# Transposes and bias products placed between a pair's two groups, x asked for one pair later, and a narrower rule for shared weights

## The diff under test

- Matrices: a batch's matrix is now taken from an earlier batch only if that batch stands in an earlier group; one that repeats only within its group is loaded for each.
- x: pair 1 is asked for by SyncE behind the first four matrices (it was asked for by ScalarE's queue at the start), pair 2 behind matrix 11 and so on: one pair ahead in place of two. The ring of transposed x has two places instead of three.
- TensorE: the four bias gathers (two for each call) all come before the first products; the transposes of pair m+1, and at every other pair four bias products, stand between the two groups of pair m.
- The copies into the ring, still of three groups, run two groups ahead up to group 9 and then three ahead.

The diff without its renamed declarations:

```diff
@@ -18,7 +18,8 @@
     GROUPS = B // G
     PAIRS = GROUPS // 2
     W_RING = 3
-    XT_RING = 3
+    XT_RING = 2
+    LANDED = GROUPS // 2
     OUT_BANKS = 6
     IN_FLIGHT = 16
     DIRECT = 2 * G
...
@@ -46,15 +47,15 @@
             return ctx.enter_context(nc.semaphore(name))
 
         w_sb = sb("w_sb", [P, B * MATRIX], f32)
-        w_ring = sb("w_ring", [P, W_RING, G, E, H], f32)
+        w_ring = sb("w_ring", [P, W_RING, G, MATRIX], f32)
         x_sb = sb("x_sb", [P, GROUPS, J, D], f32)
         xt_sb = sb("xt_sb", [P, XT_RING, 2, J, E, P], f32)
         ids_row = sb("ids_row", [1, DIRECT], i32)
         ids_all = sb("ids_all", [C, B], i32)
         ids_diagonal = sb("ids_diagonal", [B, B], f32)
         ids_col = sb("ids_col", [B, 1], f32)
-        after = sb("after", [B, B], f32)
-        not_before = sb("not_before", [B, B], f32)
+        ahead = sb("ahead", [B, GROUPS, G], f32)
+        may_serve = sb("may_serve", [B, B], f32)
         same = sb("same", [B, B], bf16)
         exponent = sb("exponent", [B, 1], i32)
         weight = sb("weight", [B, 1], i32)
...
@@ -141,10 +142,9 @@
             bank = g if g < GROUPS - 1 else g + j
             return out_ps[bank % OUT_BANKS][:, j]
 
-        def matrix(g, b):
-            if g < OWN:
-                return w_sb[:, (g * G + b) * MATRIX:(g * G + b + 1) * MATRIX]
-            return w_ring[:, g % W_RING, b].rearrange("p e h -> p (e h)")
+        def matrix(n):
+            g, b = divmod(n, G)
+            return w_sb[:, n * MATRIX:(n + 1) * MATRIX] if g < OWN else w_ring[:, g % W_RING, b]
 
         def copy_weights(eng, copy, mine, g):
             if g == OWN:
...
@@ -157,7 +157,7 @@
             for b in range(G):
                 eng.wait_ge(w_loaded[g * G + b], 16)
                 if b % 2 == mine:
-                    copy(matrix(g, b), slot(slots[b // 2])).then_inc(w_copied[mine], 1)
+                    copy(matrix(g * G + b), slot(slots[b // 2])).then_inc(w_copied[mine], 1)
 
         @block.sync
         def _(sp):
...
@@ -174,7 +174,8 @@
                 ids = values(sp, ids_row[0:1, g * G:(g + 1) * G], C - 1)
                 for b in range(G):
                     load_matrix(g * G + b, ids[b] * (D * H))
-            load_x(sp, 2)
+                if g == 0:
+                    load_x(sp, 1)
             sp.wait_ge(source_made, 1)
             for start, end in ((DIRECT, 16), (16, 32), (32, 48), (48, 64)):
                 sources = values(sp, source_row[0:1, start:end], C * ABSENT)
...
@@ -183,8 +184,8 @@
                         sp.wait_ge(bias_split, BANDS)
                     load_matrix(n, sources[n - start], bounds_check="skip_entire_dma")
                     m, at = divmod(n, 2 * G)
-                    if at == G - 1 and m + 2 < PAIRS:
-                        load_x(sp, m + 2)
+                    if at == G - 1 and m + 1 < PAIRS:
+                        load_x(sp, m + 1)
 
             for m in range(PAIRS - 1):
                 sp.wait_ge(added, 2 * m + 2)
...
@@ -201,7 +202,6 @@
             for g in range(2):
                 act.dma_start(x_sb[:, g].rearrange("p j d -> p (j d)"), x_dram[:, g]).then_inc(x_head_loaded[g], 16)
             act.dma_start(table[:, :], bias).then_inc(table_loaded, 16)
-            load_x(act, 1)
 
             def copy(dst, src):
                 return nc.scalar.activation(dst, src, ACT.Copy)
...
@@ -213,13 +213,13 @@
                 copy(xt_sb[:, m % XT_RING].rearrange("p g j e s -> p (g j e s)"), xt_ps[:].rearrange("p g j e s -> p (g j e s)")).then_inc(xt_ready, 1)
 
             copy_transposes(0)
-            copy_transposes(1)
-            for m in range(PAIRS):
-                for g in (2 * m + 2, 2 * m + 3):
-                    if g < GROUPS:
-                        copy_weights(act, copy, 0, g)
-                if m + 2 < PAIRS:
-                    copy_transposes(m + 2)
+            placed = OWN
+            for m in range(PAIRS - 1):
+                copy_transposes(m + 1)
+                until = 2 * m + (4 if 2 * m < LANDED else 5)
+                for g in range(placed, min(until, GROUPS)):
+                    copy_weights(act, copy, 0, g)
+                placed = until
 
         @block.gpsimd
         def _(pool):
...
@@ -227,7 +227,8 @@
                 return nc.gpsimd.iota(out, pattern=[[step, columns]], base=base, channel_multiplier=multiplier,
                                       allow_small_or_imprecise_dtypes=True)
 
-            count(after[:], B, 1, -1).then_inc(after_made, 1)
+            nc.gpsimd.iota(ahead[:], pattern=[[G, GROUPS], [0, G]], base=0, channel_multiplier=-1,
+                           allow_small_or_imprecise_dtypes=True).then_inc(ahead_made, 1)
             count(exponent[:], 1, 0, -2, TOP).then_inc(exponent_made, 1)
             count(off_diagonal[:], P, -1, 1).then_inc(off_diagonal_made, 1)
             count(category[:], 1, 0, 1).then_inc(category_made, 1)
...
@@ -238,8 +239,6 @@
         @block.vector
         def _(dve):
             nc.vector.memset(counters[:], 0.0).then_inc(counters_step, 1)
-            dve.wait_ge(after_made, 1)
-            nc.vector.tensor_scalar(not_before[:], after[:], 0.0, None, ALU.is_ge).then_inc(not_before_made, 1)
             dve.wait_ge(exponent_made, 1)
             nc.vector.tensor_scalar(weight[:], exponent[:], 23, None, ALU.logical_shift_left).then_inc(counters_step, 1)
             dve.wait_ge(counters_step, 2)
...
@@ -247,6 +246,10 @@
             nc.vector.tensor_copy(counters[:, 32:33], weight[:].bitcast(f32)).then_inc(counters_step, 1)
             dve.wait_ge(off_diagonal_made, 1)
             nc.vector.tensor_scalar(ident[:], off_diagonal[:], 0.0, None, ALU.is_equal).then_inc(ident_made, 1)
+            dve.wait_ge(ahead_made, 1)
+            dve.wait_ge(ident_made, 1)
+            nc.vector.scalar_tensor_tensor(out=may_serve[:], in0=ahead[:].rearrange("p g b -> p (g b)"), scalar=1.0, in1=ident[0:B, 0:B],
+                                           op0=ALU.is_ge, op1=ALU.add).then_inc(may_serve_made, 1)
             dve.wait_ge(row_made, 1)
             nc.vector.tensor_scalar(row_in_tile[:], row[:], P // TILES - 1, None, ALU.bitwise_and).then_inc(row_step, 1)
             nc.vector.tensor_scalar(row_in_part[:], row[:], HALVES * G - 1, None, ALU.bitwise_and).then_inc(row_step, 1)
...
@@ -257,13 +260,13 @@
             nc.vector.tensor_tensor(batch_here[:], batch_row[:], row_in_part[:].to_broadcast([P, HALVES * G]), ALU.is_equal).then_inc(row_step, 1)
             dve.wait_ge(row_step, 3)
             nc.vector.tensor_copy(own_rows[:], batch_here[:].unsqueeze(2).to_broadcast([P, HALVES * G, M])).then_inc(own_rows_made, 1)
-            dve.wait_ge(not_before_made, 1)
+            dve.wait_ge(may_serve_made, 1)
             dve.wait_ge(ids_loaded, 16)
             dve.wait_ge(ident_made, 1)
             nc.vector.tensor_tensor_reduce(out=ids_diagonal[:], in0=ids_all[0:B, :], in1=ident[0:B, 0:B], scale=1.0, scalar=0.0,
                                            op0=ALU.mult, op1=ALU.add, accum_out=ids_col[:]).then_inc(ids_col_made, 1)
             dve.wait_ge(ids_col_made, 1)
-            nc.vector.scalar_tensor_tensor(out=same[:], in0=ids_all[0:B, :], scalar=ids_col[:, 0:1], in1=not_before[:],
+            nc.vector.scalar_tensor_tensor(out=same[:], in0=ids_all[0:B, :], scalar=ids_col[:, 0:1], in1=may_serve[:],
                                            op0=ALU.is_equal, op1=ALU.mult).then_inc(same_made, 1)
             nc.vector.tensor_scalar(base_row[:], ids_all[0:1, :], float(D * H), -float(ABSENT), ALU.mult, ALU.add).then_inc(base_made, 1)
             dve.wait_ge(base_made, 1)
...
@@ -305,13 +308,15 @@
                         dve.wait_ge(multiplied, GROUPS + j)
                         nc.vector.tensor_tensor(x_sb[:, g, j], rows_ps(g, j), x_sb[:, g, j], ALU.add).then_inc(added, 1)
 
-            split_bias(0)
+            for n in range(BANDS):
+                split_bias(n)
+            placed = OWN
             for g in range(GROUPS):
                 add_x(g)
-                if g + 2 < GROUPS:
-                    copy_weights(dve, nc.vector.tensor_copy, 1, g + 2)
-                if g == 1:
-                    split_bias(1)
+                until = g + (3 if g < LANDED else 4)
+                for to_place in range(placed, min(until, GROUPS)):
+                    copy_weights(dve, nc.vector.tensor_copy, 1, to_place)
+                placed = until
 
         @block.tensor
         def _(pe):
...
@@ -327,21 +332,26 @@
                             made = nc.tensor.transpose(xt_ps[:, half, j, e, :], x_sb[:, 2 * m + half, j, e::E], ident[:])
                     made.then_inc(transposed, 1)
 
-            def own_bias(g, first):
+            def own_bias(g, first=True):
                 band, half, tile = g * G // BAND, g // TILES % HALVES, g % TILES
                 rows = slice(tile * P // TILES, (tile + 1) * P // TILES)
                 if g >= OUT_BANKS:
```

(60 more changed lines are left out.)

## The computation

```
x: (64, 64, 256) f32, ids: (64,) in 0..63, W: (64, 256, 256) f32, b: (64, 256) f32
out = x + einsum('bsd,bdh->bsh', x, W[ids]) + b[ids][:, None, :]
```

## Where the time went without the edit

| | |
|---|---|
| time, median of 3 | 59.8 us (59.62 to 59.8) |
| profiled execution: its own time / its span | 60.16 us / 58.4 us |
| busy, share of the span: TensorE, VectorE, ScalarE | 79%, 49%, 43% |
| DMA | 19.34 MB, mean 331 GB/s |
| loads of matrices | 64 of 256 KB asked for, median 7.2 us to landing (skipped ones counted) |
| loads of x | 2 of 256 KB, 7 of 512 KB |
| chain that ended last | TensorE 47%, DMA 17%, SyncE's queue 14% |

### One profiled run, no edit

How to read it: one execution, slowest core, us unless ns; L and a number is a source line. 1 busy time by engine, 2 the same in 40 slices (tenths; PEclk the granted TensorE clock), 3 DMA queues, 4 the chain that set the end, 5 groups by cost and what they waited for, 6 DMA issues and landing times.

```text
span 58.4 us, 1758 instructions
## 1 busy us (share of the span) xinstructions
PE 45.9 (79%) x598; PEld 28.4 (49%) x598; DVE 28.6 (49%) x78; ACT 25.4 (43%) x37; POOL 1.2 (2%) x11
## 2 busy tenths in 40 slices
PE   0004999999989139999999999999999987699300
PEld 0004748454736026376566657557656636277000
DVE  2606828000471279681586385288341845766300
ACT  0080060700804089459349824993857625610000
POOL 5200000000000000000000000000000000000000
PEclk9999999999999995589999999999999999999999
DMA  0789999999999999999999999998899999627730
GB/s 0 187 234 319 368 380 401 404 392 389 382 396 380 389 387 385 389 386 386 387 400 373 390 387 387 390 389 289 327 393 399 404 397 394 237 94 286 259 107 4
DMA packets 10603, 19.34 MB, mean 331 GB/s; under 512 B 1058, under 2 KB 1378, under 8 KB 10594
## 3 DMA queue, kind: packets, MB, share of 16 engines
q1 hardware_dynamic: 9954, 18.11, 84.3%
q10 hardware_dynamic: 640, 1.11, 6.2%
HBM read 21.05 MB, written 4.19 MB: 432 GB/s over the span
## 4 chain that ended last, share of the span: by engine, by line
PE 47%; DMA 17%; SPq 14%; issue 7%; ACT 4%; ACTq 4%; DVE 1%
PE out_ps L355 36%; DMA w_sb<-in_L_cond_W 15%; SPq L170 10%; PE xt_ps L327 9%; ACTq L129 3%; SPq L129 2%; ACT w_ring L207 2%; DMA ids_row<-in_itok_B 2%; ACT xt_sb L207 2%; SPq L137 1%; PE out_ps L340 1%; DVE x_sb L306 1%; ACTq L207 0%; ACTq L158 0%
## 5 line engine op out<-in xcount | busy, mean ns | idle before, releaser
L355 PE MATMUL out_ps<-w_ring,xt_sb 128*32 128x256 f32 x448 | 27.3, 394 | 3.5 <-ACT w_ring L207 2.7
L207 ACT ACTIVATE w_ring<-w_sb 128x512 f32 x28 | 16.7, 625 | 15.9 <-DMA w_sb<-in_L_cond_W 10.5
L355 PEld LDWEIGHTS out_ps<-w_ring,xt_sb 128*32 128x32 f32 x448 | 15.3, 112 | 13.5 <-issue 6.4
L302 DVE TENSOR_TENSOR x_sb<-out_ps,x_sb 128x512 f32<-128x512 f32 x15 | 10.3, 689 | 11.9 <-PE out_ps L355 7.2
L160 DVE COPY w_ring<-w_sb 128x512 f32 x28 | 11.0, 425 | 8.8 <-DMA w_sb<-in_L_cond_W 3.5
L327 PE MATMUL xt_ps<-ident,x_sb 128*128 128x128 f32 x64 | 11.5, 334 | 0.1
L327 PEld LDWEIGHTS xt_ps<-ident,x_sb 128*128 128x128 f32 x64 | 9.6, 212 | 3.5 <-issue 3.4
L207 ACT ACTIVATE xt_sb<-xt_ps 128x1024 f32<-128x1024 f32 x8 | 8.1, 1018 | 7.1 <-PE xt_ps L327 5.4
L355 PE MATMUL out_ps<-w_sb,xt_sb 128*32 128x256 f32 x64 | 4.3, 428 | 0.0
L370 PE MATMUL out_ps<-same,counters 64*33 64x64 bf16 x1 | 0.2, 206 | 5.1 <-DVE same L266 5.1
L355 PEld LDWEIGHTS out_ps<-w_sb,xt_sb 128*32 128x32 f32 x64 | 2.1, 124 | 2.0 <-issue 1.2
(11 more groups left out here) (33 smaller groups left out, 7.2 us busy)
## 6 DMA issues: line engine op xcount, KB each, us to landing
w_sb<-in_L_cond_W SPq DMA_DIRECT2D x64, 256.0 KB, 7.2
out<-x_sb SPq DMA_DIRECT2D x7, 512.0 KB, 6.1
x_sb<-in_x SPq DMA_DIRECT2D x6, 512.0 KB, 8.4
x_sb<-in_x ACTq DMA_DIRECT2D x2, 256.0 KB, 2.8
x_sb<-in_x ACTq DMA_DIRECT2D x1, 512.0 KB, 5.2
out<-x_sb SPq DMA_DIRECT2D x1, 256.0 KB, 2.0
out<-x_sb SPq DMA_DIRECT2D x2, 128.0 KB, 2.4
table<-in_L_cond_b ACTq DMA_DIRECT2D x1, 64.0 KB, 3.6
```

The lines of the kernel that those rows point to most:

```text
L207: return nc.scalar.activation(dst, src, ACT.Copy)
L302: nc.vector.tensor_tensor(x_sb[:, g], out_ps[g % OUT_BANKS][:], x_sb[:, g], ALU.add).then_inc(added, 1)
L355: made = nc.tensor.matmul(rows_ps(g, j)[b * M:(b + 1) * M], xt_sb[:, g // 2 % XT_RING, g % 2, j, e, b * M:(b + 1) * M], matrix(g, b)[:, e ...
```

## Expected

It took late weights before group 3, with a slowed clock after, and lagging ring copies at the end as the bounds. Gains of 2.0 and 1.0 us less 0.8 us gave 59.8 - 3.0 + 0.8 = 57.6 us, range 56.0 to 59.2.

## On the chip

New time over old: 0.968, so faster.

The changed kernel takes 57.78 us (median of 4, 57.28 to 57.92) against 59.71 us (median of 4, 59.13 to 59.8) beside it: ratio 0.968, 95% interval 0.960 to 0.977. In a second series the ratio is 0.966 (0.954 to 0.978). The profiled executions took 60.16 and 57.92 us, each the longest on record in its series. The profiled span fell from 58.4 to 56.1 us; 19.34 MB are moved as before.

What follows compares the result with a forecast made beforehand.

Steps and rivals of the forecast that it cites:

- Earlier landings: Nearly every matrix: x asked for one pair later leaves 512 KB fewer ahead, so matrices land 1.35 us earlier at 387 GB/s.
- Group 3 to start at 20.0 us, group 9 near 36.0 us: TensorE: group 3 starts at 20.0 instead of 21.4 us, group 9 near 36.0 instead of about 38.0 us, gaining 2.0 us.
- Full clock in place of the half-rate stretch: Group 3 on TensorE: its 32 products run at full clock, avoiding 3.23 us against about 1.8 us, a 1.4 us loss.
- The copies three groups ahead: Ring copies from group 12 on: running three groups ahead takes away TensorE's last 1.0 us of idle.
- One matrix loaded again within a group of four: Matrix loads: one matrix that repeats only within its own group is loaded again, costing 0.68 us.
- ScalarE's order may take back a little in the tail: Tail: ScalarE does transposes first, then groups 13 and 14, which may cost a little; no separate size given.
- The strongest way to be slower: Several in-group repeats give TensorE shorter waits where its clock falls again, 1.4 us each: 60.3 us; slower given 0.09.
- the order on TensorE: Inside the pair: transposes and four bias products give TensorE some 1.5 us of other work where it waited for group 3.

## Afterwards

### Why the prediction was right

The time was forecast at 57.6 us and came out at 57.78 us; the direction and most of the mechanism held, and the closeness of the number is partly luck, as the terms below show. The main cause of the gain is that TensorE waits less for its matrices, and two parts of the change make it: 512 KB of x fewer stand ahead of nearly every matrix, and at the end the copies into the ring run three groups ahead instead of two. TensorE's waits fell from 3.6 to 1.8 us, its busy time from 45.9 to 45.5 us, and the last add came 2.03 us sooner. These two parts alone, in the old order of TensorE, took 57.87 us against 59.41 us for the kernel before beside them, a ratio of 0.977 (0.967 to 0.988); the whole change gave 0.966 in the same series. With x put back to two pairs ahead, the changed kernel took 58.63 us (ratio to the kernel before 0.998, 0.987 to 1.009), with the copies put back to two ahead 58.32 us (0.994, 0.985 to 1.004). By the ratios either step back loses nearly the whole gain; by the medians it loses 0.9 and 0.5 us of 1.9 us. The changed kernel did not run beside these two, so how the gain divides between x and the copies stays open.

- **Earlier landings, priced at 1.35 us from 512 KB at 387 GB/s.** Right in kind, somewhat too large. Over eight profiles, three of kernels with x two pairs ahead and five with x one pair ahead, the copy of group 3's last matrix began at 20.00 and 18.86 us on average and that of group 9's last matrix at 37.06 and 35.92 us: 1.1 us both times. The single pair of profiles scatters around that: 1.57 us at group 3, where the same copy of the kernel before began at 20.69 us in one profile and at 19.60 us in another, and 0.93 us at group 9.
- **Group 3 to start at 20.0 us, group 9 near 36.0 us, 2.0 us gained there.** Mis-sized: 20.78 and 36.46 us, 1.5 us gained. Group 9's last matrix was copied at 35.87 us and was ready at 36.30 us, so the landing that came 0.93 instead of 1.35 us sooner left no room for 36.0 us. The forecast also left the start out, and that is what delayed group 3: all four bias gathers come first, TensorE then waits 0.50 us for group 0's matrices, and group 0's products run at half pace, 3.64 us against 1.93 us for group 1's. Over groups 0 and 1 that is 1.3 us more busy time than before (5.6 and 4.3 us). Little of it reaches the end: in a second profile of the changed kernel TensorE was at group 1 1.1 us sooner, then waited 1.20 us for a matrix of group 5, and ended its products only 0.1 us sooner.
- **Full clock in place of the half-rate stretch, 1.4 us.** Seen in the profiled pair (3.23 us against 1.93 us for a group that runs by itself), but no fixed term. The kernel before doesn't always fall into it: in one series three of seven executions had the mean granted clock of the profile with the stretch (0.971) and took 1.1 us more (60.07 and 58.98 us), whatever wait stood ahead of it included; in another none of eleven had it, and the ratio was the same there (0.966). A run with 32 added products ahead of group 3 kept its clock at 1.00 and took 59.39 us, but the matrices came sooner in it and left only some 0.2 us to wait, so it tests neither the clock nor its price. So how much of the gain is the clock's stays open. On the clock the Trainium skill ("TensorE: Matmul & The Clock Gate", part 1) says that the array starts at half rate, that activity releases it, and that how many matmuls run slow first varies from run to run. The durations agree, though the granted clock on record reads 1.00 there: the same first 64 products of the kernel before took 4.3 us in one profile and 5.1 us in another, 0.8 us apart.
- **The copies three groups ahead, 1.0 us at the end.** Right in kind, half the size: the kernel before's waits of 0.54 and 0.46 us at the end are gone, and with the copies put back to two ahead such waits came back, 0.52 and 0.58 us. But behind the start of group 9 the changed kernel has a new wait of 0.38 us, and from there to the last product it gained 0.5 us.
- **One matrix loaded again within a group of four, 0.7 us.** Wrong: none. The bytes stayed at 19.34 MB. The ids that repeat within a group (2 in group 4, 6 in group 14) had all occurred in an earlier group and are still skipped. With this term the forecast took off 0.8 us that never came, and it had put the gain at group 9 and the gain behind it 0.5 us too high each: 3.0 us less 0.8 us against 1.5 and 0.5 us measured. The two errors nearly cancelled, and that is luck.
- **ScalarE's order may take back a little in the tail.** Right in kind, wrong in place. ScalarE copies the next pair's transposed x ahead of the matrices, which left waits of 0.38 us ahead of groups 6 and 10, not in the last groups.
- **The strongest way to be slower**, shorter waits in which the clock falls again (priced at 60.3 us, for which no sum was given), did not come: no wait of TensorE after its start was longer than 0.5 us in the first profile of the changed kernel, and in the second a wait of 1.20 us left the clock at 1.00.

That the order on TensorE (transposes and four groups' bias products between the two groups of a pair) is needed for the gain was the part of the argument that held least. In the old order the nearer x makes TensorE wait 2.25 to 2.50 us for pair 1's x at the start, and with the farther copies its last add is still only 0.3 to 0.4 us later, since the wait ahead of group 3 is then gone. Whether the order is worth 0 us (medians of all executions) or 0.6 us (the shortest ones) stays open, and the order alone, without the nearer x and the farther copies, was not tried.

### What to carry to other kernels

Where transfers run without a gap, as here at 385 to 390 GB/s, count the bytes that stand ahead of the load that is waited for: data asked for too early delays what is needed sooner, and asking later can be worth more than rearranging the engine that waits. A wait at the start and one in the middle can be exchanged for each other: follow an edit to the last instruction and not only to the wait that it removes. Before a run that fills a wait is read, look in its own trace whether the wait would have been there; here one matrix came 1.1 us sooner and took the wait away. And price a half-rate stretch only as often as the executions show it. Their mean granted clock is a hint, no more: the changed kernel's profile has 0.990 with the clock at 1.00 as long as TensorE works, and the fall stands behind its last product.

### What was not expected of the hardware

- The granted clock in the records is 1.00 from the start, yet in the changed kernel TensorE's first eight transposes took 1.98 us and later ones 1.23 us, and products began at 114 ns each (3.64 us for 32) and went on at 60 ns (1.93 us for 32). From 11 to 12 us 16 of them start, as many as the kernel before starts from 22 to 23 us at a granted clock of 0.50. The start at half pace has to be read from the durations.
- A wait of 2.20 us was followed by a granted clock of 0.50 in the profile of the kernel before. Waits of 2.25 and 2.50 us close to the start, with x asked for later in the old order, were followed by transposes of 1.98 us while the record read 1.00, and one of 1.20 us at 25 us in the changed kernel by no slow products at all.
- The time from the last add to the end of the span was 2.1 to 4.1 us over the eight profiles (3.4 before, 3.1 after, 4.1 in the old order with x and copies changed, 2.1 with the copies two ahead). These 2 us are as much as the whole gain, so the last add alone does not tell the time; how much of them is the kernel's and how much chance was not tested.
